# Mixture of experts: from all eight experts for every token to two, through tables in DRAM

### What does this kernel compute?

```python
h = h + attn(layernorm(h))                       # 12 heads of 16
x = layernorm(h)
logits = gelu(x @ w1 + b1) @ w2 + b2             # 192 -> 96 -> 8 experts
topv, topi = top_k(softmax(logits), 2)
sparse = sum(one_hot(topi, 8) * topv[..., None], axis=-2)
sparse = sparse / (sum(sparse, -1) + 1e-8)       # weights of the two experts, 0 for the other six
z = gelu(einsum('bsh,ehd->bsed', x, down_w) + down_b)        # 192 -> 256, for each expert
moe = einsum('bseh,bse->bsh', einsum('bsed,edh->bseh', z, up_w), sparse)
return h + layer_norm(x + moe, gamma, beta)
```

### What was edited?

The 48 pairs of block and expert go. After attention, the norm and the router of the six blocks run by themselves. VectorE finds the two best experts of each token with `max` and `max_index`; TensorE multiplies the one-hot choices by a triangular matrix, which gives every token its rank within its expert. GpSimd scatters each token's normalised row, with the token's number in a 193rd column, into a DRAM table that has a region for each expert: one indirect DMA for each sub-tile of 118 rows and each of the two choices, 48 in all. VectorE computes the plan: which expert and which rows each of 30 tiles of 256 rows has. Then come the 30 tiles: SyncE loads 256 rows, TensorE transposes them, ScalarE and VectorE split them in a high and a low part, VectorE copies the expert's down weights and bias to a fixed place (its address is read into a register), TensorE and ScalarE make down, gelu and up, VectorE takes the result out of PSUM, and GpSimd scatters it by token number with two indirect DMAs of 128 rows each. When all has been scattered, the two results of each token are read back by block, weighted, added and normalised. The router's first product is in plain fp32 here, with `w1` unsplit.

```diff
+NSLOT = (TOPK * T + E * (SLOT - 1)) // SLOT          # TOPK 2, SLOT 256: 30
+XBUF, YBUF, CBUF = 3, 4, 3
...
 # SyncE
-            block_loop(sp, stores)
+            sp.wait_ge(x_scattered, 16 * TOPK * NTILE)
+            sp.wait_ge(plan_done, 1)
+            for i in range(NSLOT):
+                if i >= XBUF:
+                    sp.wait_ge(xs_mm, i - XBUF + 1)
+                    sp.wait_ge(dest_done, i - XBUF + 1)
+                row = sp.value_load(at_row[0:1, i:i + 1], min_val=0, max_val=XROWS - SLOT)
+                rows = x_dram[bass.ds(row, SLOT), :].rearrange("(s p) c -> p s c", p=128)
+                load(x_rows[i % XBUF][:, :, 0:C], rows[:, :, 0:C], x_in[i % XBUF])
+                load(x_rows[i % XBUF][:, :, C:XR], rows[:, :, F0:XW], x_in[i % XBUF])
+            for u in range(YBUF):
+                sp.wait_ge(y_scattered[u], 16 * HALF * len(range(u, NSLOT, YBUF)))
...
 # TensorE
-                down(0)
-                for e in range(E):
-                    if e + 1 < E:
-                        down(e + 1)
-                    if e in between:
-                        between[e](i + 1)
-                    up(e)
-            block_loop(pe, experts)
+            for i in range(2):
+                rows_in(i)
+            for i in range(NSLOT):
+                down(i)                 # 10 products of 256 columns
+                if i + 2 < NSLOT:
+                    rows_in(i + 2)      # 4 transposes of 128 x 128
+                if i >= 1:
+                    up(i - 1, pe.value_load(at_b[0:1, i - 1:i], min_val=0, max_val=2 * E - 2))   # 4 products of 192 columns
...
 # VectorE
+            def choose(n):              # one block: bias, 4 max, 4 max_index, one-hot, counts
...
+            def rows(n):                # one block: rank + region -> row numbers
...
+            def stage(i):
+                if i >= 2:
+                    dve.wait_ge(down_mm, i - 1)
+                    dve.wait_ge(z_done, i - 1)
+                at = dve.value_load(at_wd[0:1, i:i + 1], min_val=0, max_val=(E - 1) * ED)
+                v.tensor_copy(slot_w[i % 2][:], wd[:, :, bass.ds(at, ED)].bitcast(F32))
+                at = dve.value_load(at_b[0:1, i:i + 1], min_val=0, max_val=2 * E - 2)
+                v.tensor_copy(slot_b[i % 2][:], down_b[:, bass.ds(at, 2)]).then_inc(staged, 1)
+            def slot_parts(i):
+                u, xb = i % 2, slot_banks(i)[0]
+                dve.wait_ge(xs_hi, i + 1)
+                v.tensor_tensor(x_lo[u][:].rearrange("p c n -> p (c n)"), bank[xb][:, 0:2 * SLOT],
+                                x_hi[u][:].rearrange("p c n -> p (c n)").bitcast(F32), ALU.subtract).then_inc(xs_lo, 1)
+                dve.wait_ge(x_in[i % XBUF], 32 * (i // XBUF) + 32)
+                d = x_rows[i % XBUF][:, :, XR - 1]
+                v.copy_predicated(d, beyond[:, i, :], spare_row[:, i, :]).then_inc(dest_f, 1)
+                dve.wait_ge(dest_f, i + 1)
+                if i >= YBUF:
+                    dve.wait_ge(y_scattered[i % YBUF], 16 * HALF * (i // YBUF))
+                v.tensor_copy(dest_i[i % YBUF][:], d).then_inc(dest_done, 1)
+            def slot_results(i):
+                dve.wait_ge(up_mm, i + 1)
+                if i >= YBUF:
+                    dve.wait_ge(y_scattered[i % YBUF], 16 * HALF * (i // YBUF))
+                v.tensor_copy(y_slot[i % YBUF].rearrange("p h c -> p (h c)"), bank[slot_banks(i)[2]][:, 0:HALF * C])\
+                    .then_inc(slot_out, 1)
+            for i in range(NSLOT):
+                if i + 2 < NSLOT:
+                    stage(i + 2)
+                    slot_parts(i + 2)
+                if i >= 1:
+                    slot_results(i - 1)
+            slot_results(NSLOT - 1)
...
+            def add_experts(n):         # one block: 2 x 4 multiply-adds, 4 statistics, 4 means, 4 scalings
...
+            for n in range(NBLK):
+                add_experts(n)
+                if n >= 1:
+                    finish(n - 1)       # 4 multiply-adds with h
...
 # GpSimd
+            for n in range(1, NBLK):
+                if n + 1 < NBLK:
+                    second_deviation(n + 1)
+                second_copy(n)          # x2[1] <- x2[0], 118 x 768
+                scatter_tokens(n - 1)   # 8 indirect DMAs of 118 rows
+            scatter_tokens(NBLK - 1)
+            for n in range(NBLK):
+                add_beta(n)
+            for i in range(NSLOT):
+                pool.wait_ge(dest_done, i + 1)
+                pool.wait_ge(slot_out, i + 1)
+                for h in range(HALF):
+                    pool.indirect_dma_start(
+                        out=y_dram[:, :], out_offset=bass.IndirectOffsetOnAxis(ap=dest_i[i % YBUF][:, h:h + 1], axis=0),
+                        in_=y_slot[i % YBUF][:, h, :], in_offset=None).then_inc(y_scattered[i % YBUF], 16)
```

More of the change, by code:

```diff
@@ L73 @@
 DRAIN = 5
+TOPK = 2
+SLOT = 256
+HALF = SLOT // 128
+NSLOT = (TOPK * T + E * (SLOT - 1)) // SLOT
+REGION = T + SLOT
+XW = C + 1
+XR = C + F1 + 1
+XROWS = E * REGION + SLOT
+YROWS = TOPK * T + NSLOT * SLOT
+NTHR = -(-T // SLOT)
+XBUF, YBUF, CBUF = 3, 4, 3
 Q_PART = [0, 0, 0, 1, 1, 1, 2, 2]
@@ L204, in build @@
         wd_1_raw, o = carve(area_c, o, [128, E * ED])
[L205 to L212, removed]
+        xT, o = carve(area_c, o, [CP, 2, BLK])
         xn, o = carve(area_c, 0, [TT, NTILE, C])
         w_tok, _ = carve(area_c, o, [128, KP, C])
[L217 to L220, removed]
+        z, y_slot, y_tok, o = [None] * 2, [None] * YBUF, [None] * CBUF, 0
+        for u in range(2):
+            z[u], o = carve(area_c, o, [128, 2, SLOT])
+        for u in range(YBUF):
+            y_slot[u], o = carve(area_c, o, [128, HALF, C])
+        for u in range(CBUF):
+            y_tok[u], o = carve(area_c, o, [TT, TOPK * SUB, C])
+        y_out, o = [None] * 2, 0
+        for u in range(2):
+            y_out[u], o = carve(area_c, o, [TT, SUB, C])
         n_stats = sb("n_stats", [TT, NTILE, 6])
@@ L247, in build @@
         g1 = sb("g1", [CP, BLK])
[L248 to L251, removed]
+        logit, top_v, shifted, expl = (sb(name, [TT, NTILE, E]) for name in ("logit", "top_v", "shifted", "expl"))
+        top_i = sb("top_i", [TT, NTILE, E], U32)
+        top_f = sb("top_f", [TT, NTILE, TOPK])
+        chosen = sb("chosen", [TT, TOPK, NTILE, E], BF16)
+        taken = sb("taken", [TT, NTILE, E], BF16)
+        taken_n = sb("taken_n", [TT, E])
+        before = sb("before", [TT, NBLK + 1, E], BF16)
+        where = sb("where", [TT, SUB, E])
+        picked = sb("picked", [TT, TOPK, SUB, E])
+        row_f = sb("row_f", [TT, TOPK, SUB])
+        row_i = sb("row_i", [TT, TOPK, NTILE], I32)
+        count = sb("count", [128, E])
+        over = sb("over", [128, E, NTHR])
+        n_tiles, tiles_to = sb("n_tiles", [128, E]), sb("tiles_to", [128, E])
+        fill = sb("fill", [128, XW])
+        fill_at = sb("fill_at", [TT, E], I32)
+        row_at = sb("row_at", [128, NSLOT])
+        ones_e = sb("ones_e", [128, E])
+        ends = sb("ends", [128, E + 1])
+        step_at, step_end = sb("step_at", [128, E]), sb("step_end", [128, E])
+        passed, weighed = (sb(name, [128, NSLOT, E]) for name in ("passed", "weighed"))
+        tile_e, tile_r, tile_left = (sb(name, [128, NSLOT]) for name in ("tile_e", "tile_r", "tile_left"))
+        beyond = sb("beyond", [128, NSLOT, HALF], U32)
+        at_row, at_wd, at_b = (sb(name, [128, NSLOT], I32) for name in ("at_row", "at_wd", "at_b"))
+        slot_b = [sb(f"slot_b{u}", [128, 2]) for u in range(2)]
+        dest_i = [sb(f"dest_i{u}", [128, HALF], I32) for u in range(YBUF)]
+        sum_k, sum_e = (sb(name, [TT, NTILE]) for name in ("sum_k", "sum_e"))
+        gate = sb("gate", [TT, NTILE, TOPK])
         n2_stats = sb("n2_stats", [TT, SUB, 6])
@@ L255, in build @@
         n2_rstd = sb("n2_rstd", [TT, SUB])
-        gate_b = sb("gate_b", [TT, SUB, E])
         stats = sb("stats", [TT, SUB, 6])
-        mv = sb("mv", [TT, SUB, 2])
-        rstd_y = sb("rstd_y", [TT, SUB])
+        mv = [sb(f"mv{u}", [TT, SUB, 2]) for u in range(2)]
+        rstd_y = [sb(f"rstd_y{u}", [TT, SUB]) for u in range(2)]
         vy = sb("vy", [TT, SUB])
@@ L288, in build @@
             ("v_mm", "v_out", "o_out", "sum2_tp", "rsum2_done", "rep_done", "rsum2_tp", "onorm_done", "proj_mm", "h_added"))
[L289 to L294, removed]
+        g1_mm, g1_done, logit_mm, logit_done = (sem(n) for n in ("g1_mm", "g1_done", "logit_mm", "logit_done"))
+        down_mm, z_done, up_mm = (sem(n) for n in ("down_mm", "z_done", "up_mm"))
+        fin_dve, mv_done, vy_done, rstdy_done, y_done = (sem(n) for n in
+            ("fin_dve", "mv_done", "vy_done", "rstdy_done", "y_done"))
+        y_stored = [sem(f"y_stored{u}") for u in range(2)]
         block = ctx.enter_context(nc.Block())
@@ L408, in _, with blank @@
-            sp.wait_ge(y_stored, 32 * NBLK)
+            def blank(row):
+                load(x_dram[row, :].rearrange("(s p) c -> p s c", p=128),
```

(268 more changed lines are left out.)

335 lines of the change are left out of this document (154 added, 181 removed).

### What did one profiled run look like?

One profiled execution on the slowest core, in us unless ns is written; L12 is line 12 of the kernel. 1 busy time (PEld: TensorE's weight loads), 2 busy tenths in 40 slices (PEclk: granted clock), 3 DMA queues, 4 the chain that ended last, 5 costly groups with the idle time before them and its releaser, 6 DMA issues.

```text
span 599.6 us, 13932 instructions
## 1 busy us (share of the span) xinstructions
PE 551.1 (92%) x4462; PEld 457.6 (76%) x4462; DVE 386.1 (64%) x1282; ACT 309.9 (52%) x1044; POOL 149.2 (25%) x176
## 2 busy tenths in 40 slices
PE   6969865999999999999997999999999999999990
PEld 3445433877878787878775899999999999999990
DVE  2465644789989988998896353843834736737333
ACT  0216655889889898989884233232332432322220
POOL 5015530112131313131345410512404204204000
PEclk9969977999999999999999699999999999999996
DMA  8302999998999999999930000100000000000000
GB/s 270 78 2 99 190 240 119 81 117 87 115 94 106 93 106 93 106 92 127 110 118 2 25 1 0 31 20 24 15 10 24 24 0 24 24 0 2 25 1 24
DMA packets 75635, 40.76 MB, mean 68 GB/s; under 512 B 57261, under 2 KB 74383, under 8 KB 75407
## 3 DMA queue, kind: packets, MB, share of 16 engines
q1 hardware_dynamic: 74052, 38.56, 50.1%
q10 hardware_dynamic: 1040, 1.81, 1.0%
q0 software_dynamic: 512, 0.02, 0.1%
HBM read 27.09 MB, written 8.74 MB: 60 GB/s over the span
## 4 chain that ended last, share of the span: by engine, by line
PE 72%; DVE 7%; DMA 6%; SPq 5%; POOL 4%; issue 3%; ACT 1%; DVEq 0%; POOLq 0%; ACTq 0%
PE bank L675 21%; PE bank L499 19%; SPq L320 5%; DMA area_a<-qk_parts 5%; PE bank L621 3%; PE bank L420 3%; POOL area_b L1132 2%; PE bank L580 2%; DVE area_d L952 2%; PE bank L542 2%; PE bank L547 2%; PE bank L448 2%; PE bank L583 2%; PE bank L558 1%; PE bank L486 1%
## 5 line engine op out<-in xcount | busy, mean ns | idle before, releaser
L816 ACT ACTIVATE area_e<-bank,late 128x472 f32<-128x472 f32 x96 | 62.4, 655 | 148.6 <-PE bank L499 148.6
L675 PE MATMUL bank<-w_up,area_e 128*118 128x192 f32 x768 | 132.1, 326 | 0.0
L741 ACT ACTIVATE area_d<-bank,neg_max 128x177 f32<-128x177 f32 x288 | 116.7, 416 | 29.7 <-DVE neg_max L935 28.3
L1069 DVE SCALAR_TENSOR_TENSOR area_c<-bank,gate_b,area_c 118x192 f32<-118x192 f32 x192 | 69.8, 412 | 94.3 <-PE bank L675 93.9
L675 PEld LDWEIGHTS bank<-w_up,area_e 128*118 128x118 f32 x768 | 125.2, 182 | 1.8
L952 DVE SCALAR_TENSOR_TENSOR area_d<-area_d,rsum,late 128x177 f32<-128x177 f32 x288 | 105.1, 419 | 0.1
L1168 POOL TENSOR_TENSOR rsum_rep<-rsum,one 128x256 f32<-128x256 f32 x48 | 29.4, 612 | 184.0 <-DVE rsum L961 180.8
L741 ACT ACTIVATION_READ_ACCUMULATOR area_d<-bank,neg_max 128x1 f32 x288 | 60.8, 211 | 0.0
L748 ACT ACTIVATE area_d<-bank 128x369 f32<-128x369 f32 x96 | 45.7, 477 | 4.4 <-PE bank L565 3.8
L940 DVE TENSOR_REDUCE neg_max<-bank 128x2 f32<-128x354 f32 x96 | 47.7, 497 | 0.0
L935 DVE TENSOR_REDUCE neg_max<-bank 128x1 f32<-128x177 f32 x96 | 32.4, 338 | 20.5 <-PE bank L542 20.1
(11 more groups left out here) (138 smaller groups left out, 1135.5 us busy)
## 6 DMA issues: line engine op xcount, KB each, us to landing
area_a<-qk_parts SPq DMA_DIRECT2D x128, 72.0 KB, 5.0
area_a<-qk_parts SPq DMA_DIRECT2D x128, 66.4 KB, 5.3
qk_parts<-area_b SPq DMA_DIRECT2D x18, 354.0 KB, 4.6
area_a<-in_x_patch SPq DMA_DIRECT2D x6, 392.0 KB, 5.2
hn_b<-area_h SPq DMA_DIRECT2D x16, 144.0 KB, 2.6
out<-y_out SPq DMA_DIRECT2D x12, 177.0 KB
area_c<-hT ACTq DMA_DIRECT2D x5, 354.0 KB, 3.4
w_up<-in_w_up SPq DMA_DIRECT2D x1, 1536.0 KB, 11.6
```

What stands on the lines that cost most here:

```text
L675: last = mm(bank[4 + 2 * (e % 2) + s // 2][0:TT, C * (s % 2):C * (s % 2) + C], z[e % 2][:, half, TT * s:TT * s + TT], w_up[:, 2 * e + half ...
L741: ins = fn(e1[k % 2][:, w, :], src[w], ACT.Exp, bias=neg_max[k % 2][:, w:w + 1], accum_out=sum1[k % 2][:, w:w + 1])
L816: fn(z[e % 2][:, half, :], bank[half][:, 0:BLK], ACT.Gelu, bias=down_b[:, 2 * e + half:2 * e + half + 1]).then_inc(z_done, 1)
L1069: ins = v.scalar_tensor_tensor(out=acc[:, s, :], in0=bank[4 + 2 * (e % 2) + s // 2][0:TT, C * (s % 2):C * (s % 2) + C], scalar=gate_b[:, s ...
```

### What were the times without the change?

| | |
|---|---|
| median of 3 runs | 602.04 us |
| span of the profiled execution | 599.6 us |
| PE busy | 551.1 us (92%) |
| DVE busy | 386.1 us (64%) |
| ACT busy | 309.9 us (52%) |
| POOL busy | 149.2 us (25%) |
| 400 to 500 us: PE / DVE / ACT / POOL busy | 100.00 / 51.31 / 30.53 / 20.43 us |

### Did it help?

Run time went up by 29.9%.

The kernel after takes 778.82 us (median of 4 runs, 776.9 to 782.01), the kernel before 600.56 us on the same chip (597.24 to 602.05). The ratio is 1.299, with a 95% interval of 1.293 to 1.304: the change makes the kernel 30% slower.

What follows compares the result with a forecast made beforehand. TensorE was taken to bound the kernel before; after, three stages in a row: routing to 420 us, tiles 98 to 518, landing and combination to 565, tail 10, sum 575 us, range 535 to 632.

Steps and rivals of the forecast that it cites:

- The combination: Last stage: 5 us for scatters landing and reading back, then six blocks at 7 us each, 42 us, to 565 us.
- 3.0 us a tile: Expert tiles: VectorE about 3.0 us, GpSimd's two scatters 2.6; 30 tiles and the filling take 98 us, to 518 us.
- 1.1 us of down products, 0.65 of up products and 0.4 of transposes: TensorE's work in each of 30 tiles, some 65 us in all, so TensorE no longer sets the pace.
- 16 products: Expert stage before the change: 16 up products take 2.60 us on TensorE, alternating with 10 down products of 2.16 us.
- 1.3 us a scatter: Routing: GpSimd's issue of each 118-row indirect DMA was estimated at 1.3 us; 48 make 62 us.
- The rival in the forecast: Indirect DMA issue proportional to rows, 2.1 us: routing grows 38 us, tiles another 36, time about 649 us; slower overall 0.27.
- not at 420: End of routing: with scatters, copies, roots and the start, the last row lands near 420 us.
- the 163 forecast: TensorE's expert work: a saving of about 163 us, from 228 us to some 65 us.
- stages in a row would eat most of the saving: After attention: three stages that used to overlap follow one another, mostly eating the saving of about 163 us on TensorE.

### Why was the prediction wrong?

**The main cause of the loss is two hand-overs through DRAM, not the arithmetic.** The shape of the transfers by which the results are read back by token and stored costs 93.2 us, and too few buffers for the row numbers of the scatter cost 59.1 us. With the read-back and the stores cut in 112 and 6 partitions the kernel took 685.59 us instead of 778.82; with eight buffers for the row numbers in place of four 719.68; with both 629.57, where the kernel before took 600.27. These two explain 149.2 of the 178.3 us by which 778.82 exceeds the 600.56 of before.

**The combination was costed by VectorE's passes and not by its bytes: this is the step that failed most.** The forecast gave the landing of the scatters and the reading back 5 us once, and then 7 us a block for VectorE, 47 us in all; 129.7 us were measured. The vector work was right: blocks follow one another every 7.13 us once the transfers are cut in two. But each block has two reads and a store of 354 KB whose leading dimension is 118 sub-tile rows, and these went at 47 GB/s at a DMA share of 0.14: 7.8 us each, 23.4 us a block, 140 us for the 18 of them. The same rows in the same order, each transfer cut in 112 and 6 partitions, moved at up to 305 GB/s. The Trainium skill, page "DMA: Bandwidth & Descriptors", section "Why a DMA increments its semaphore by 16 and not by 1", says that a DMA uses the largest number of engines, up to 16, that divides the size of the slowest dimension on both sides. For 118 = 2 x 59 that is 2, and by an estimate from this rule 2 of 16 engines busy would be a share of 0.125; the trace's 0.14 is near it. For 112 it is 16. The trace of the kernel before already showed the limit, in the DMA view of 500 to 590 us (GB/s in 40 slices). Behind the load at the start, the two groups of slices that reach 47 are the stores of two blocks, also of 118 partitions:

```profile
GB/s 161 0 0 0 0 8 37 47 47 23 0 0 0 0 0 0 0 0 0 7 0 0 0 0 26 39 47 47 2 7 0 0 0 0 0 4 0 0 0 0
```

They go no higher. Before, a block's 354 KB of stores had some 42 us to hide behind; the change puts three times those bytes where nothing else is left to do.

**The tile was costed by its busiest engine, and a buffer loop set it.** The forecast said 3.0 us a tile, bound by VectorE, and the scatters' landing was not in it. Measured were 5.14 us. VectorE writes the row numbers of tile i + 2 while it works at tile i. With four buffers it must first wait for the scatter of tile i - 2, whose result was taken out just before; issue, landing, cast, result copy and hand-over follow one another. With eight buffers the tile took 2.94 us. That this lies near 3.0 is luck, for TensorE set it, busy 78.78 of 85 us: the forecast gave it 1.1 us of down products, 0.65 of up products and 0.4 of transposes, and they took 1.20, 1.30 and 0.44. The forecast read the 16 records of 2.60 us before as 16 products; the code has 8 there (four sub-tiles, two halves), two records for each fp32 product, so 4 products are half of the 2.60 us.

**The routing was forecast at 1.3 us a scatter and took 1.94.** 48 x 0.64 is 31 of the 47 us by which the last row was late. Two pauses of 4.4 and 7.2 us of GpSimd's issue and the landing of the last scatter, 6.6 us, would cover the other 16; the forecast did not say how much it had allowed for the landing. The rival in the forecast, an issue in proportion to the rows, was put at 2.1 us, which is the figure for 128 rows; from 0.52 us for 32 it is 1.93 us for 118. That meets the 1.94 by luck and is wrong in kind: the issue itself took 0.94 us for 112 rows and 1.63 for 118, with 192 as with 193 columns, and 0.97 for 128 rows of 192 columns. The rival's time of 649 us was still 130 us short of 778.82, because it too left out the two causes above. With both removed the span is 627.3 us, and of the 52 us by which that exceeds the forecast 48 are in the routing: the last row lands at 468.1 us, not at 420. The others nearly cancel: the tiles take 8 us more and all that follows 4 us less than forecast.

**What held.** TensorE was the bound before, and its work did fall, though by 99 us busy and not by the 163 forecast: 30 tiles of 2.94 us are 88 us in place of 65, and the rest was not taken apart. The estimate that stages in a row would eat most of the saving was right in kind. With both main costs gone the kernel is still 4.7% slower. In its routing, 118-row scatters take 1.94 us with their gap; at the 1.27 us of 128 rows, 48 of them would be 32 us shorter by an estimate from these durations. That is about the 29.3 us left, but a routing with padded rows was not run. So it stays open whether the design can be brought level; in none of the forms that ran is it faster.

### What carries over to other kernels?

Before work is moved from an engine to DRAM and back, cost every transfer by its bytes and its leading dimension, from a transfer of that shape in the old trace, even one that was hidden; and cut a count such as 118 in 112 and 6. When a step is issued ahead and its buffer is freed by a transfer, count the distance from the write to the transfer that frees it, with the in-order work between: four buffers, two ahead and one behind, left none. The issue cost of one row count says nothing for another; probe it with spare transfers beside the real ones.

### What was not expected of the hardware?

- Transfers of 118 partitions went at 47 GB/s, 7.8 us for 354 KB; cut in 112 and 6 partitions they went at up to 305 GB/s. SyncE's queue itself is held: with others in flight issuing one took 7.83 us, against 0.77 us for the two pieces of a split store.
- GpSimd's issue of an indirect DMA is not monotonic in the rows: 0.94 us for 112, 1.63 for 118, 0.97 for 128, and 0.30 us between two.
- Twice in the routing GpSimd's issue stopped for 4.4 and 7.2 us, behind the 17th and the 34th scatter, at the same places in the kernel after and in the three kernels with the transfers cut, with eight buffers, or with both (4.4 us, and 7.0 to 8.5). Behind the 68th, in the tiles of the kernel after, it stopped for 3.7 us. In the routing of the kernel with three more scatters behind each block's eight no such stop is seen. All three counts are multiples of 17; the cause was not found.
